# Two-layer gated cross-attention block on eight cores: earlier taps, more skewed tiles and spare products in the mixing stage

## The chip, the cores and the metric

The program runs on the eight cores of one Trainium2 chip (two dies, cores 0 to 3 and 4 to 7). Each core takes two of the 16 batch rows and never talks to another core. The metric is the device time of the slowest core, in microseconds (us).

## What is computed

The reference cut to what matters here. The change lies in the first line (the mixing stage) and, in six short places on TensorE, at its borders and at those of the last line.

```python
x = x + tanh(g_xattn[0]) * mix(ctx, layernorm(x), ssm_kernel, D)   # per batch row: 32 heads of 8 channels, length 512
x = x + tanh(g_ffn[0])   * moe_8_experts_top2(layernorm(x))        # plus shared expert
x = x + tanh(g_xattn[1]) * masked_attention(layernorm(x), ctx)     # 16 heads
x = x + tanh(g_ffn[1])   * four_expert_ffn(layernorm(x))           # rows dealt to experts in turn

def mix(k=v=ctx, q, taps, D):
    kv  = einsum('bhil,bhjl->bijhl', k, v)             # 8 x 8 products for each head and position
    y   = causal_convolution(kv, taps[h])              # by FFT in the reference
    out = y + kv * D[h]
    return einsum('bijhl,bhil->bjhl', out, q)
```

## The kernel before, in words

**Stages.** `program` runs four stages: mixing (`mix_phase`, L135 to L552), then, behind a barrier of all engines (L70), experts (`moe_phase`), attention (`attention_phase`) and the last feed-forward (`ffn_phase`). The three last overlap at their borders; mixing and experts do not, since the barrier stands between them.

**Mixing.** The convolution of head `h` is a product of a Toeplitz matrix with `kv`. The matrix is never stored: a DMA reads the zero-padded taps of the head from HBM with a step of one element from partition to partition, which lays a "skewed" tile of 128 x 512 in SBUF (256 KB, `mix_skew`, L202); TensorE multiplies its four 128 x 128 blocks into four widths of `kv` (`convolve`, L388). There are six skewed tiles (`SKEWS`, L139); head `h` reuses the tile of head `h` - 6, so SP waits for the convolution of `h` - 6 before it issues the load. All loads of taps come from `taps_pad` (L168), a copy in HBM that the kernel writes itself: GpSimd clears the margins of `pad` (L224, L225), SP loads the taps between them (L193), VectorE adds `D[h]` to the tap of lag 0 (L516), SP stores `pad` (L197) and waits for the store before the first skewed load.

**Per head.** Each of the 32 heads goes through these engines in order: TensorE `convolve(h)` into one of four PSUM banks `mix_psY` (L388); VectorE `gate(h)`, three products with the queries into one of four `mix_z` (L481, L483, L486); GpSimd adds the halves of `mix_z` into `mix_zs` (L284); VectorE `sums(h - 2)` reduces `mix_zs` (L495) and, after each fourth head, folds (L501); ScalarE copies the rest of the four heads' result to `mix_oc` (L360). GpSimd also makes the products `mix_kv` of the next group of four heads (L245, L247), and ScalarE their squares (L306). A bank of `mix_psY` and a buffer of `mix_z` come free when the head four back has been gated and added, so no engine can be more than about four heads in front of the next.

**Other work laid between the heads.** GpSimd does nine `split` pieces (L259 to L268: masks, context rows, attention weights) after the heads listed in `PIECES` (L141: 6, 9, 11, 13, 15, 18, 21, 24, 26). VectorE makes the low parts `gu_lo` of the first expert's weights after heads 10 to 13 (L531). ScalarE issues the loads of those weights (1.5 MB in four parts, L338) and of the context rows (1 MB, L341) ahead of its first group of heads, then makes the high parts `gu_hi` (L344) as they land, and only then copies the first group's result (L360). At the fourth group it loads the attention's weights `w_qkv` into a part of `gu_raw`, once all `gu_lo` are made (L356, L357), and at the fifth it makes `w_hi` (L366). SP loads the second expert's weights into `gu_raw` once all `w_lo` are made (L220). VectorE also normalises `x` ahead of the heads (L448 to L467), the first half of it after head 25 and the second after the last head.

**Around it.** TensorE turns the normalised rows ahead of the first head and after heads 1 and 2 (`turn`, L409), turns the finished rows back (L399), makes the key projections (L434) after the last head, and then the last two turns. In the experts stage its first work is the router's products (L764 to L766). At the end of the attention it turns `yT` back (L1366), after which `ffn_phase` turns its rows (L1621) and makes the gate products (L1614 to L1616).

## Time and profile before

| what | us |
|---|---|
| time, median of 3 runs | 431.31 |
| lowest and highest of the 3 | 412.88, 435.86 |
| the profiled execution's own time | 410.13 |
| its span on the slowest core (core 6) | 408.3 |
| spans of the eight cores | 399.1 to 408.3 |
| PE busy, DVE busy, ACT busy, POOL busy in the span | 361.3, 259.8, 181.5, 174.7 |

PE is TensorE, DVE is VectorE, ACT is ScalarE, POOL is GpSimd and SP is SyncE. The profile counts from the first to the last instruction of a core; the execution's own time has 1.83 us more outside the span. A busy TensorE need not be one that sets the pace: in the mixing stage it is kept busy by heads that other engines let through.

### The profile page before, as it was taken

Reading aid. Unit: us, or ns where it says so; the run is one execution under the profiler, and the core shown is the slowest. Engines: PE = TensorE matmul, PEld = TensorE weight load, DVE = VectorE, ACT = ScalarE, POOL = GpSimd, SP = SyncE. Lnnn points to the kernel's source line nnn. Section 1 sums busy time; section 2 is a strip of 40 time slices with the busy share of each in tenths; the row PEclk is TensorE's granted clock in tenths of the full one; section 3 lists DMA queues with packets and bytes.
Section 4 is the critical chain, followed back from the end, with each engine's and each line's share of the span. In section 5 each row is a group of like instructions: output and inputs, shape, how many; then the busy total and the mean of one; then the engine's idle time right before and its main releaser. Section 6 shows DMA issues by size and latency. Waiting matters only on the chain.

```text
span 408.3 us, 5312 instructions; the slowest of 8 cores (399.1 to 408.3 us)
## 1 busy us (share of the span) xinstructions
PE 361.3 (88%) x1696; PEld 259.4 (64%) x1696; DVE 259.8 (64%) x470; ACT 181.5 (44%) x322; POOL 174.7 (43%) x161
## 2 busy tenths in 40 slices
PE   0596979686999999999999799999999898869996
PEld 0495868575788888888888665445544443258784
DVE  3664879887723637074453779978777661587572
ACT  2262401035331443240340477876777575753470
POOL 4569699935701733031130374010440973353431
PEclk9997789898999999999999999999999998968999
DMA  6899996322675383620061364746457445182331
GB/s 153 179 213 248 245 247 138 88 120 79 199 271 176 80 224 109 214 96 1 2 173 53 121 168 137 227 116 178 125 139 168 138 108 190 34 303 87 132 141 53
DMA packets 25718, 59.95 MB, mean 147 GB/s; under 512 B 4701, under 2 KB 4957, under 8 KB 24919
## 3 DMA queue, kind: packets, MB, share of 16 engines
q1 hardware_dynamic: 23691, 54.66, 47.1%
q10 hardware_dynamic: 2000, 4.95, 4.0%
q8 instruction: 14, 0.23, 0.2%
q14 instruction: 13, 0.11, 0.1%
HBM read 50.23 MB, written 9.08 MB: 145 GB/s over the span
## 4 chain that ended last, share of the span: by engine, by line
PE 61%; DVE 6%; DMA 5%; ACT 1%; issue 1%; POOL 1%; ACTq 0%; DVEq 0%
PE att_psB L1381 7%; PE att_psS L1420 6%; PE att_psO L1340 5%; DMA att_qk<-att_mrow 5%; PE moe_psD L765 3%; PE moe_psD L764 3%; PE moe_psD L766 3%; PE moe_psU L764 3%; PE moe_psG L765 3%; PE moe_psG L764 3%; PE moe_psU L766 3%; PE moe_psU L765 3%; PE moe_psG L766 3%; DVE att_nmax L1454 2%; PE att_psS L1340 1%
## 5 line engine op out<-in xcount | busy, mean ns | idle before, releaser
L1454 DVE TENSOR_REDUCE att_nmax<-att_psS 128x1 f32<-128x512 f32 x128 | 79.6, 684 | 19.7 <-PE att_psS L1420 19.7
L1321 ACT ACTIVATE att_pt<-att_psB 128x512 f32<-128x512 f32 x128 | 69.2, 595 | 30.8 <-PE att_psB L1381 21.7
L388 PE MATMUL mix_psY<-mix_kv,mix_skew 128*128 128x288 f32 (+3 forms) x256 | 53.0, 371 | 11.5 <-DMA mix_skew<-taps_pad 4.3
L388 PEld LDWEIGHTS mix_psY<-mix_kv,mix_skew 128*128 128x128 f32 x256 | 47.0, 220 | 17.7 <-issue 6.3
L1420 PE MATMUL att_psS<-att_qk 128*128 128x512 f32 x128 | 55.6, 441 | 1.3 <-DVE att_nmax L1454 0.7
L1381 PE MATMUL att_psB<-att_qk 128*128 128x512 f32 x128 | 52.3, 418 | 4.1 <-DMA att_qk<-att_mrow 3.6
L666 POOL TENSOR_TENSOR moe_hid<-moe_hid,cwb 128x512 f32<-128x512 f32 x12 | 19.0, 1591 | 75.6 <-DVE moe_hid L892 54.2
L1420 PEld LDWEIGHTS att_psS<-att_qk 128*128 128x128 f32 x128 | 23.8, 187 | 32.5 <-DVE att_nmax L1454 27.2
L892 DVE TENSOR_TENSOR moe_hid<-moe_psU,moe_act_g 128x512 f32<-128x512 f32 x15 | 10.3, 690 | 50.1 <-issue 30.7
L284 POOL TENSOR_TENSOR mix_zs<-mix_z 128x352 f32<-128x352 f32 x32 | 30.6, 968 | 15.3 <-DVE mix_z L486 15.2
L722 ACT ACTIVATE moe_act_g<-moe_psG 128x512 f32<-128x512 f32 x15 | 8.9, 599 | 59.4 <-PE moe_psG L766 59.4
L1381 PEld LDWEIGHTS att_psB<-att_qk 128*128 128x128 f32 x128 | 24.0, 190 | 17.1 <-ACT att_pt L1321 8.6
L1340 PE MATMUL att_psO<-att_pt,att_va 128*32 128x512 f32 x224 | 29.6, 604 | 0.7 <-ACT att_pt L1321 0.5
L1541 POOL TENSOR_TENSOR ffn_dn_lo<-ffn_dn_raw,ffn_dn_hi 128x512 fp32r<-128x512 f32 x12 | 15.4, 1301 | 20.5 <-DVE ffn_xa L1714 7.8
L1227 POOL TENSOR_TENSOR att_yo<-att_osb,mbc 128x512 f32<-128x512 f32 x4 | 5.1, 1287 | 42.4 <-ACT att_osb L1280 25.0
L495 DVE TENSOR_REDUCE mix_psQ<-mix_zs 128x88 f32<-128x352 f32 x32 | 16.5, 518 | 7.0 <-POOL mix_zs L284 4.0
L481 DVE TENSOR_TENSOR mix_z<-mix_psY,mix_qq 128x256 f32<-128x256 f32 x32 | 13.3, 415 | 10.0 <-PE mix_psY L388 7.8
L765 PE MATMUL moe_psD<-moe_dn_lo,moe_h_hi 128*128 128x512 f32 x48 | 19.2, 399 | 0.0
L764 PE MATMUL moe_psD<-moe_dn_hi,moe_h_hi 128*128 128x512 f32 x48 | 18.9, 394 | 0.0
L766 PE MATMUL moe_psD<-moe_dn_hi,moe_h_lo 128*128 128x512 f32 x48 | 18.8, 392 | 0.0
L360 ACT ACTIVATE mix_oc<-mix_psQ 128x160 f32<-128x160 f32 x8 | 2.4, 301 | 34.6 <-DVE mix_oc L501 34.6
L1688 DVE TENSOR_TENSOR ffn_gu_lo<-ffn_gu_raw,ffn_gu_hi 128x1024 fp32r<-128x1024 f32 x12 | 14.9, 1277 | 0.4 <-ACT ffn_gu_hi L1556 0.3
(277 smaller groups left out, 821.2 us busy)
## 6 DMA issues: line engine op xcount, KB each, us to landing
mix_skew<-taps_pad SPq DMA_DIRECT2D x32, 256.0 KB, 6.3
att_qk<-att_lay SPq DMA_DIRECT2D x31, 208.0 KB
gu_raw<-in_moe_gu SPq DMA_DIRECT2D x4, 1536.0 KB, 7.4
ffn_gu_raw<-in_ffn_gu SPq DMA_DIRECT2D x16, 256.0 KB, 4.2
ffn_gu_raw<-in_ffn_gu SPq DMA_DIRECT2D x8, 512.0 KB, 5.6
moe_dn_raw<-in_moe_dn SPq DMA_DIRECT2D x5, 768.0 KB, 5.6
cwb<-cw_rows SPq DMA_DIRECT2D x12, 256.0 KB
att_lay<-moe_k_hi SPq DMA_DIRECT2D x8, 256.0 KB, 7.3
```

The costliest lines, as they stand in the source:

```text
L284: pool.tensor_tensor(zs[:, h % RING].rearrange("p l w s -> p l s w"), z[:, h % RING, :, 0:4, :], z[:, h % RING, :, 4:8, :], ALU.add).then_ ...
L388: mm = pe.matmul(psY[h % 4][:, lag * PAIRS:LB * PAIRS], skew[:, h % SKEWS, lag * P:(lag + 1) * P], kv[:, g % 2, h % QUAD, 0:LB - lag, :].r ...
L495: dve.tensor_reduce(o[g % 2][:, i], zs[:, h % RING], AX.X, ALU.add).then_inc(sum_ok, 1)
L666: pool.tensor_tensor(hid[:, j % 2, :], hid[:, j % 2, :], cwb[:, u % 2, c, :], ALU.mult).then_inc(hid2_ok, 1)
L764: pe.matmul(o, w_hi, x_hi, start=first, stop=False)
L765: pe.matmul(o, w_hi, x_lo, start=False, stop=False)
L766: return pe.matmul(o, w_lo, x_hi, start=False, stop=last)
L1321: act.activation(pt[:, e % PTS, k, j, :], psB[(8 * e + i) % 3][:], ACT.Exp).then_inc(exp_ok, 1)
L1340: mm = pe.matmul(psOut(g)[2 * HD * h:2 * HD * (h + 1), :], va[:, b, k, h0 + h, :], pt[:, (2 * g + h // 2) % PTS, k, h % 2, :], start=(k == ...
L1381: pe.matmul(psB[n % 3][:], room(e)[:, 1, j, k * P:(k + 1) * P], room(e)[:, 0, j, :], start=True, stop=True).then_inc(b_ok, 1)
L1420: pe.matmul(psS[n % 3][:], room(u)[:, 0, j, k * P:(k + 1) * P], room(u)[:, 1, j, :], start=True, stop=True).then_inc(s_ok, 1)
L1454: dve.tensor_reduce(nmax[:, u % 2, j, k:k + 1], psS[n % 3][:], AX.X, ALU.max, negate=True).then_inc(max_ok, 1)
```

## The change

Names and lines here are those of the changed kernel.

**Taps.** The padded taps come in from the host (`taps` is 32 x 640 now), so GpSimd clears nothing. Heads 0 to 3 (`DIRECT`) load their skewed tiles straight from this input; the later ones still from `taps_pad`. As the input lacks `D[h]`, VectorE adds it to the four tiles itself (`diagonal`, L556), with a flipped identity `flip` that GpSimd makes (L276 to L279) and a copy of `D` in every partition (`skips`, L202). There are ten skewed tiles in place of six.

**Order of the other work.** The nine pieces of GpSimd stand after other heads; the four `gu_lo` stand after heads 23, 24, 27 and 28; ScalarE issues the loads of context rows, attention weights and first expert's weights at its groups 1 to 4 and waits for them there; the attention's weights have a buffer of their own; the context's second and third parts are loaded by SP after heads 8 and 14 in place of 5 and 7.

**Spare products.** Results that nobody reads: ten 128 x 128 with the identity ahead of the first turn; three and six of 128 x 512 around the mixing's last two turns; three ahead of the attention's last turning back, six ahead of the last stage's first turn and three behind it.

```diff
-    SKEWS = 6
+    SKEWS = 10
+    DIRECT = 4
     HALF = MH // KC
-    PIECES = (6, 9, 11, 13, 15, 18, 21, 24, 26)
+    PIECES = (6, 9, 18, 20, 21, 22, 25, 27, 29)
+    LOWS = (23, 24, 27, 28)
...
+            def skewed(h, taps):
+
+                sp.dma_start(skew[:, h % SKEWS, :], bass.AP(tensor=taps.tensor, offset=h * PADW, ap=[[1, P], [1, L]])
+                             ).then_inc(skew_in[h % SKEWS], 16)
+
+            sp.dma_start(pad[:], d["taps"]).then_inc(taps_in, 16)
             sp.dma_start(skip[:], d["skip"]).then_inc(skip_in, 16)
-            sp.wait_ge(pad_zero, 2)
+            sp.dma_start(skips[:], d["skip_row"].broadcast_to((P, MH))).then_inc(skips_in, 16)
+            skewed(0, d["taps"])
             sp.wait_ge(pad_ok, 1)
             sp.dma_start(taps_pad, pad[:]).then_inc(pad_out, 16)
-            sp.wait_ge(pad_out, 16)
-            for h in range(MH):
+            for h in range(1, MH):
+                if h == DIRECT:
+                    sp.wait_ge(pad_out, 16)
                 if h >= SKEWS:
                     sp.wait_ge(conv_ok, h - SKEWS + 1)
...
-            sp.wait_ge(s["wlo_ok"], 3)
+            sp.wait_ge(s["gulo_ok"], LB)
             sp.dma_start(m["gu_raw"][:], d["moe_gu"][1]).then_inc(s["gu_in"], 16)
...
+                if g in (1, 2):
+                    act.dma_start(cr[:, g - 1], d["ctx_rows"][:, g - 1]).then_inc(cr_in[g - 1], 16)
+                if g == 2:
+                    act.dma_start(w_raw[:], d["w_qkv"]).then_inc(w_in, 16)
+                if g == 3:
+                    gate_load(0)
+                    gate_load(1)
+                    for b in range(BC):
+                        act.wait_ge(cr_in[b], 16)
+                        act.activation(cr_hi[:, b], cr[:, b], ACT.Copy).then_inc(chi_ok, 1)
                 if g == 4:
+                    gate_load(2)
+                    gate_load(3)
                     act.wait_ge(w_in, 16)
-                    act.activation(w_hi[:], w_raw, ACT.Copy).then_inc(whi_ok, 1)
+                    act.activation(w_hi[:], w_raw[:], ACT.Copy).then_inc(whi_ok, 1)
+                if g in (4, 5):
+                    gate_high(2 * g - 8)
+                    gate_high(2 * g - 7)
...
             pe.wait_ge(s["ident_ok"], 1)
+            for n in range(10):
+                pe.matmul(psO[0][:, 0:P], ident[:], ident[:], start=True, stop=True)
...
+            def spare(count):
+
+                for n in range(count):
+                    pe.matmul(psQ[0][:], w_hi[:, 1, n % KC, 0:P], cr_hi[:, 0, n % KC, :], start=True, stop=True)
+
+            pe.wait_ge(x1_ok, ROWT)
+            spare(3)
             for n in range(2, ROWT):
                 turn(ROWT + n, psZ[n], zt_ok, s["kraw_ok"], n - 1)
+            spare(6)
...
+            def diagonal(h):
+
+                if h == 0:
+                    dve.wait_ge(skips_in, 16)
+                    dve.wait_ge(flip_ok, 1)
+                dve.wait_ge(skew_in[h], 16)
+                dve.scalar_tensor_tensor(out=skew[:, h, 0:P], in0=flip[:], scalar=skips[:, h:h + 1], in1=skew[:, h, 0:P],
+                                         op0=ALU.mult, op1=ALU.add).then_inc(diag_ok, 1)
...
             outputs(GROUPS - 1, LB - 1)
             turn(GROUPS - 1)
+            ffn["spare"](pe, 3)
             pe.wait_ge(yT0_ok, 1)
...
+        spare(pe, 6)
         turn(0)
+        spare(pe, 3)
         gate(0)
...
+    def spare(pe, count):
+        pe.wait_ge(guhi_ok, LB)
+        weights = part("gu_hi", 0)
+        for n in range(count):
+            pe.matmul(psT[1][:], weights[:, n % LB, 0:P], weights[:, n % LB, 0:FI], start=True, stop=True)
```

**How the order moves.** First the queue of SP at the start of the program, before the change. `mix_pad` is the padded taps in SBUF, `taps_pad` their copy in HBM, `mix_cT` the context of eight heads.

```order
L193 DMA mix_pad<-in_taps 32x512
L194 DMA mix_skip<-in_skip 32x1
L197 DMA taps_pad<-mix_pad 32x640 [waits pad_ok,pad_zero]
L202 DMA mix_skew<-taps_pad 128x512 [waits pad_out]
L202 DMA mix_skew<-taps_pad 128x512 x2
L189 DMA mix_cT<-in_ctx_t 128x704
L202 DMA mix_skew<-taps_pad 128x512 x2
```

The same place after the change.

```order
L200 DMA mix_pad<-in_taps 32x640
L201 DMA mix_skip<-in_skip 32x1
L202 DMA mix_skips<-in_skip_row 128x32
L197 DMA mix_skew<-in_taps 128x512
L205 DMA taps_pad<-mix_pad 32x640 [waits pad_ok]
L197 DMA mix_skew<-in_taps 128x512 x2
L191 DMA mix_cT<-in_ctx_t 128x704
L197 DMA mix_skew<-in_taps 128x512
L197 DMA mix_skew<-taps_pad 128x512 [waits pad_out]
```

Four skewed loads no longer stand behind the store of `taps_pad`: the first stands ahead of it, three behind its issue.

Next ScalarE in the first groups of heads, before the change. `fold_ok` is VectorE's signal that four heads are folded, `gu0_in` and `cr_in` are landings of the first expert's weights and the context rows.

```order
L338 DMA gu_raw<-in_moe_gu 128x768 x4
L306 ACTIVATE mix_kv<-mix_cT 128x16x16 [waits conv_ok]
L341 DMA cwb<-in_ctx_rows 128x1024 x2
L344 ACTIVATE gu_hi<-gu_raw 128x768 [waits gu0_in0]
L344 ACTIVATE gu_hi<-gu_raw 128x768 [waits gu0_in1]
L344 ACTIVATE gu_hi<-gu_raw 128x768 [waits gu0_in2]
L344 ACTIVATE gu_hi<-gu_raw 128x768 [waits gu0_in3]
L360 ACTIVATE mix_oc<-mix_psQ 128x4x4x10 [waits fold_ok]
L363 ACTIVATE cr_hi<-cwb 128x1024 [waits cr_in0]
```

After the change, from the same squares on.

```order
L316 ACTIVATE mix_kv<-mix_cT 128x16x16 [waits conv_ok]
L369 ACTIVATE mix_oc<-mix_psQ 128x4x4x10 [waits fold_ok] x2
L371 DMA cwb<-in_ctx_rows 128x1024
L316 ACTIVATE mix_kv<-mix_cT 128x16x16 [waits conv_ok,c_in2]
L369 ACTIVATE mix_oc<-mix_psQ 128x4x4x10 [waits fold_ok]
L371 DMA cwb<-in_ctx_rows 128x1024
L373 DMA mix_w_raw<-in_w_qkv 128x1536
L316 ACTIVATE mix_kv<-mix_cT 128x16x16 [waits conv_ok]
L369 ACTIVATE mix_oc<-mix_psQ 128x4x4x10 [waits fold_ok]
L351 DMA gu_raw<-in_moe_gu 128x768 x2
L379 ACTIVATE cr_hi<-cwb 128x1024 [waits cr_in0]
L379 ACTIVATE cr_hi<-cwb 128x1024 [waits cr_in1]
```

The copies of the first four groups' results stand ahead of every wait for one of these loads, and 2.5 MB of loads have moved from ahead of the first group to groups 1 to 4.

Last VectorE between the two pairs of normalised rows, after the change.

```order
L500 TENSOR_SCALAR mix_xn<-x,mix_mv,mix_rstd 128x512
L556 SCALAR_TENSOR_TENSOR mix_skew<-mix_flip,mix_skips,mix_skew 128x128 [waits skew_in0,flip_ok,skips_in]
L556 SCALAR_TENSOR_TENSOR mix_skew<-mix_flip,mix_skips,mix_skew 128x128 [waits skew_in1]
L481 BN_STATS mix_stats<-x 128x6 [waits x_in1]
L481 BN_STATS mix_stats<-x 128x6 [waits x_in3]
```

The two additions of `D` and their waits for two skewed loads are new there; the statistics of the second pair stood right behind the first pair's rows.

## Rows read from the trace of the kernel before

**Rows 1.** Span and granted TensorE clock of cores.

```profile
core 0: 399.1 us, clock 0.973
...
core 6: 408.3 us, clock 0.957
```

**Rows 2.** Windows, core 6: busy PE, PEld, DVE, ACT, POOL; clock; DMA share; GB/s.

```profile
40.00:44.00 4.00, 4.00 (x14) 3.48 (x13) 1.47 (x3) 1.04 (x2) 0.64 (x1) 0.50 0.94 287
...
sum 30.00, PE 22.49 PEld 19.93 DVE 25.27 ACT 3.50 POOL 29.17; mean PE 7.50 PEld 6.64 DVE 8.42 ACT 1.17 POOL 9.72
```

**Rows 3.** Timeline of core 6, start of the mixing: start, us, instruction, idle before.

```profile
5.09 0.32 SPq L197 DMA_DIRECT2D taps_pad<-mix_pad  x1
9.89 1.94 PE L409 MATMUL mix_psQ<-ident,mix_xn 128*128 128x128 f32 x8 [9.89 <-DVE mix_xn L467]
9.97 1.30 SPq L202 DMA_DIRECT2D mix_skew<-taps_pad  x3
16.16 5.42 PE L388 MATMUL mix_psY<-mix_kv,mix_skew 128*128 128x288 f32 x16 [4.32 <-DMA mix_skew<-taps_pad]
19.08 0.42 DVE L481 TENSOR_TENSOR mix_z<-mix_psY,mix_qq 128x256 f32<-128x256 f32 x1 [2.09 <-issue]
25.71 0.42 DVE L481 TENSOR_TENSOR mix_z<-mix_psY,mix_qq 128x256 f32<-128x256 f32 x1
```

**Rows 4.** Timeline of core 6: gates of heads 9 and 13, a wait between.

```profile
33.12 0.41 DVE L481 TENSOR_TENSOR mix_z<-mix_psY,mix_qq 128x256 f32<-128x256 f32 x1
...
42.53 0.53 DVE L495 TENSOR_REDUCE mix_psQ<-mix_zs 128x88 f32<-128x352 f32 x1 [2.91 <-ACT mix_oc L360]
48.62 0.41 DVE L481 TENSOR_TENSOR mix_z<-mix_psY,mix_qq 128x256 f32<-128x256 f32 x1
```

**Rows 5.** Waits of ACT in the first 110 us; landing of the skewed loads.

```profile
ACT gu_hi L344 <- DMA gu_raw<-in_moe_gu: 8.1, 4, 4.6
DMA to landing us min/median/max: 4.3/6.3/14.2
```

**Rows 6.** Groups of POOL, then DVE, core 6, 16 to 90 us.

```profile
L284 POOL TENSOR_TENSOR mix_zs<-mix_z 128x352 f32<-128x352 f32 x32 | 30.6, 968 | 15.3 <-DVE mix_z L486 15.2
L245 POOL TENSOR_TENSOR mix_kv<-mix_cT 128x768 f32<-128x768 f32 x6 | 9.9, 1653 | 0.0
L265 POOL TENSOR_TENSOR cr_lo<-cwb,cr_hi 128x512 fp32r<-128x512 f32 x4 | 5.1, 1266 | 0.0
...
L247 POOL TENSOR_TENSOR mix_kv<-mix_cT 128x128 f32<-128x128 f32 x6 | 3.5, 588 | 0.0
...
L495 DVE TENSOR_REDUCE mix_psQ<-mix_zs 128x88 f32<-128x352 f32 x32 | 16.5, 518 | 7.0 <-POOL mix_zs L284 4.0 <-ACT mix_oc L360 2.9
L531 DVE TENSOR_TENSOR gu_lo<-gu_raw,gu_hi 128x768 fp32r<-128x768 f32 x4 | 4.5, 1132 | 0.0
```

**Rows 7.** First and last gate of core 6, then core 0; core 0's fourth and fourteenth.

```profile
L481 DVE TENSOR_TENSOR mix_z<-mix_psY,mix_qq x32: 407/415/425, 19.1 to 84.0; 128x256 f32<-128x256 f32 x32
L481 DVE TENSOR_TENSOR mix_z<-mix_psY,mix_qq x32: 349/415/427, 16.7 to 78.1; 128x256 f32<-128x256 f32 x32
20.79 0.41 DVE L481 TENSOR_TENSOR mix_z<-mix_psY,mix_qq 128x256 f32<-128x256 f32 x1
42.80 0.41 DVE L481 TENSOR_TENSOR mix_z<-mix_psY,mix_qq 128x256 f32<-128x256 f32 x1
```

**Rows 8.** First instruction of the experts stage: core 6's timeline, core 0's query.

```profile
96.04 0.15 POOL L646 MEMSET moe_lower<- 128x64 f32 x1 [4.34 <-POOLq L70]
L646 POOL MEMSET moe_lower<- x1: 152/152/152, 90.1 to 90.1; 128x64 f32 x1
```

**Rows 9.** Windows of core 6 with a low clock, columns as in rows 2.

```profile
96.50:100.00 3.50, 3.50 (x10) 2.71 (x9) 2.98 (x2) 3.39 (x6) 3.50 (x4) 0.52 0.68 228
365.10:370.10 5.00, 4.96 (x12) 3.88 (x13) 4.43 (x7) 1.46 (x2) 1.80 (x2) 0.54 0.18 70
361.70:365.10 3.40, 1.11 (x4) 0.71 (x4) 3.16 (x8) 1.15 (x2) 1.97 (x3) 0.50 1.02 417
```

49 lines of the change are left out of this document (24 added, 25 removed).

## Prediction

> **What bounds the kernel now.** I read the cores first, then the windows, then the timeline and the waits of the first 100 us. The slowest core is 6; core 0 ends 9.2 us sooner at about the same clock [rows 1]. The reader is to see that nearly all of it is made in the mixing: core 6 begins its experts stage at 96.04 us, core 0 at 90.1 [rows 8]. What follows takes 408.3 - 96.0 = 312.3 us on core 6 and 309.0 on core 0. A barrier stands between, so whatever the mixing saves moves all that follows, and the chip's time is that of its slowest core.
>
> Within the mixing the windows show three stretches. At the start TensorE waits for the first skewed tile: SP issues the store of the taps at 5.09, the first skewed load only at 9.97, and the first convolution starts at 16.16 after 4.32 us of idle on that load [rows 3]. VectorE is free earlier: it gates head 0 at 19.08 after 2.09 us of idle [rows 3]. In the middle the DMA engines are full (share 0.94, 287 GB/s) while POOL has 0.64 us of work in 4 and VectorE 1.47 [rows 2]: from the gate of head 9 to that of head 13, four heads, pass 48.62 - 33.12 = 15.5 us [rows 4]. ScalarE is held there by the weights it asked for (8.1 us in four waits), and behind it VectorE waits 2.91 us for ScalarE's copy of the first group [rows 4, 5]. From 50 to 80 us POOL is busy 29.17 of 30 us and VectorE 25.27 [rows 2]: there POOL sets the pace.
>
> **The start.** Skewed load 0 leaves SP fourth in its queue instead of behind the store. At roughly 0.4 us an issue (the third of [rows 3] takes 1.30 for three) that is at about 2.2 us; with the median landing of 6.3 us [rows 5] it is there at 8.5, before the first turns end at 9.89 + 1.94 = 11.83 [rows 3]. So the first convolution starts near 12, 4.2 us sooner. The first gate can't gain that: VectorE is free at 19.08 - 2.09 = 16.99, and now makes four `diagonal` additions first. The trace has no such operation; a gate's part on twice the columns takes 0.41 [rows 7] and `gu_lo`, two SBUF inputs of 768 columns, 1.13 [rows 6], so each costs from 0 to 0.41, and I take 0.3, as it is near the smaller row: 1.2 us. The second one waits for skewed load 1, issued behind the store at about 5.5; with the median landing it is there at 11.8, and I take 0.5 us of wait on the path (0 with the shortest landing, 4.3; 8 us with the longest, 14.2, which would also hold the second pair of rows and TensorE's turns). First gate: 16.99 + 1.2, near 18.2. But TensorE then has a few heads ready. Before, heads 0 to 3 took 25.71 - 19.08 = 6.6 us [rows 3]; core 0, whose tiles come sooner, took 20.79 - 16.7 = 4.1 [rows 7]. With less, 3 to 4 us, the fourth gate falls at about 21.5, 4.2 us sooner than on core 6 and 0.7 later than on core 0.
>
> **The middle.** With ten tiles SP asks for a head's taps ten heads ahead, and 2.5 MB of other loads stand behind the first groups. If no load is late, ten heads (3 to 13) are set by POOL: 10 additions of 0.97, three pairs of `mix_kv` products of 1.65 + 0.59, and two pieces of 1.27 (the nearest row, of `cr_lo`), 9.7 + 6.7 + 2.5 = 18.9 us [rows 6]. VectorE's own work is less. POOL starts this without a backlog and the gates run up to four heads ahead of it, so at most 18.9 passes; at least 12.4, ten heads at the pace of heads 3 to 9, where (33.12 - 25.71) / 6 = 1.24 us passed a head [rows 3, 4]. I take 17.5, near POOL's end: the fourteenth gate at 39.0. Core 6 has it at 48.62 [rows 4], core 0 at 42.80 [rows 7].
>
> **The rest of the heads.** From that gate to the last, core 6 takes 84.0 - 48.6 = 35.4 us, core 0 78.1 - 42.8 = 35.3 [rows 4, 7]. It is the same on both although they differ by 6 us in time and in what DMA does meanwhile, which is POOL's pace. POOL's work in it does not change: the same seven pieces stand there, only later. What is new is VectorE's four `gu_lo`, 4.5 us [rows 6], moved from the stall to heads 23 to 28, where VectorE has 30 - 25.27 = 4.7 us idle in 30 [rows 2]. Cost from 0 to 4.5; I take 1.5, since the idle is just as large as the work. Last gate: 39.0 + 35.4 + 1.5 = 75.9.
>
> On this a rule of the Trainium skill speaks against the change. A `gu_lo` of VectorE reads two SBUF tiles, as do POOL's additions, and its mean here is 1.13 us [rows 6]. By "SBUF — State Buffer", section "SBUF: two separate sides", VectorE and GpSimd share one pair of ports as an exclusive lock, and who comes second is blocked for the whole instruction. By that all 4.5 us are POOL's loss and the sum below is 3 us higher; it stands as a rival.
>
> **The tail and the rest.** From the last gate to the experts stage pass 96.0 - 84.0 = 12.0 us on core 6 and 90.1 - 78.1 = 12.0 on core 0 [rows 7, 8]. The nine spare products there lie in TensorE's idle time ahead of the last turns and behind them; at 0.2 to 0.25 us each at full clock the six last take 1.4 us beside VectorE's last low parts. Cost 0, at most 0.5. The experts stage starts at 75.9 + 12.0, about 88, on every core, since each is now held by the same engines. The slowest core then ends at 88 + 312.3 = 400.3, if core 6 keeps the longest rest; with 309.0 it would be 397.
>
> **The clock.** Two stretches run at half clock after idle or thin work: 3.5 us at 0.52 at the start of the experts stage, 5.0 us at 0.54 with the first gate products of the last stage [rows 9]. At full clock they would take 1.7 and 2.3 us less. The spare products in front of them either keep the clock or not. If not, six spare products in the last stage stand ahead of its first turn at half clock, 6 x 0.43 = 2.6 us (512 columns at 1.2 GHz, 0.43 each), against about 1 us of TensorE's idle before that turn: 1.6 us lost. In all from -4.0 to +1.6; I take -1.5, a little over the experts' part. The ten small ones at the program's start end long before 9.89 and cost nothing; the clock is at full there anyway.
>
> **The sum.** 88 + 312.3 - 1.5 = 398.8 us of span; with the 1.83 outside it 400.6 us, against 410.1 of the profiled execution: 9.5 us less, 2.3%. The median of the three runs shown is 431.31 and the lowest 412.88, 5% and 0.7% above the profiled execution; the gain is the same in all, and a median may fall on either level.
>
> **Rivals.**
> (a) *POOL alone bounds, all covers hold.* POOL's work beside the heads is 30.6 + 9.9 + 5.1 + 3.5 us and five more pieces at 1.27, 55.5 us [rows 6]. Without a gap from its first addition at 19 it ends at 74.5, the last gate stands some 1 us ahead, at 73.5, the experts stage starts at 85.5, and both half-clock stretches go: 85.5 + 309.0 to 312.3 - 4.0 + 1.8 is 392 to 396, so 394. For it: POOL's 29.17 of 30. Against: VectorE is nearly as full, and the two wait for each other through four buffers.
> (b) *The gain is small, as core 0 already has most of it.* Core 0 had neither the late start nor as long a stall. If the DMA engines stay the bound in the middle, since the bytes are the same (DMA share 0.94), the change lifts core 6 only to core 0's level: experts at 90 to 91, and 90.5 + 312.3 + 0.5 + 1.8 = 405. A page agrees with its premise: "DMA: Bandwidth & Descriptors", section "Issuing engines are not separate DMA queues", says that loads from all issuers share the same 16 engines; the sum stands without it. Against: the skewed loads, the only ones the path needs there, now come first.
> (c) *The port's lock.* POOL loses all of `gu_lo`'s 4.5 us: 403.6.
> (d) *Slower: ScalarE waits three times.* At groups 3, 4 and 5 ScalarE now waits for context rows, `w_qkv` and first expert's weights, with copies and squares of the heads queued behind it. If each wait is a full longest landing, 14.2 [rows 5], less the 7.4 us between groups (four heads at 35.4 / 18), each costs 6.8, together 20.5 us: 400.6 + 20.5 = 421. It decides from the point where the three together exceed 17.7 us (the 9.5 gained and 2% more). For it: the 8.1 us that such waits took before. Against: two of the three are asked for a group or two ahead.
> (e) *The direct taps don't come early:* skewed load 1 takes the longest landing and holds VectorE and with it the second pair of rows: 5 to 8 us of the start are gone, 406 to 408.
>
> **How the numbers follow.** A measurement of this kernel can tell about 2% (8.2 us) from no change. Chances: forecast 0.42, with its own range 397 to 403; (a) 0.22; (b) 0.18; (c) 0.08; (e) 0.05; (d) 0.05. Faster by over 2% means below 401.9: (a) and most of the forecast, 0.38 of 0.42, 0.60 in all. Slower by over 2%: (d), 0.05. The rest, 0.35, is within 2%. The low end is 392, just under (a). The high end holds (b), (c) and (e) up to 408; the shown runs of one kernel spread from 412.88 to 435.86, and 400.6 x 431.31 / 412.88 = 418.5, so a median that falls on the upper level lies there. I set it at 419.
>
> **What would show it right or wrong.** Right: the first convolution near 12 us and the first gate near 18 on all cores, the fourteenth gate at 37 to 41, the last at 73 to 78, the experts stage at 85 to 90 on all cores within 2 us of each other; ScalarE's waits for loads in the first 60 us mostly gone; POOL over 90% busy from about 22 us on; the clock at full in the first 4 us of the experts stage. Wrong: a gap of over 3 us between two gates in the first 40 us, a wait of VectorE for skewed load 1 of over 2 us, a stall of ScalarE at groups 3 to 5 behind which VectorE waits, or an experts stage that starts after 90. It would also be wrong if the mixing gains as said and the later stages give it back, since I move them as one block.

## The result and the profile after

| | before | after |
|---|---|---|
| time, median (us) | 431.92 (410.16 to 445.17) | 408.99 (405.62 to 436.77) |
| runs | 17 | 17 |
| profiled execution's own time | 410.1 | 407.7 |
| span of the slowest core | 408.3 (core 6) | 405.6 (core 4) |

The ratio of after to before is 0.9908, 95% interval [0.9879, 0.9937]. It is taken over the executions in which no core's clock was lowered late in the program: most executions of before and one of after had such cores, so the two medians are not comparable, three runs below have no ratio, and where a profile below is of such an execution the lowering sets in at 108 us or later, behind the mixing. So the kernel is 0.9% faster, some 3.8 us, where the prediction said 2.3%. The change does most of what it says in the middle of the mixing, and loses at the start.

The spans and clocks of two cores after [rows 1]:

```profile
core 4: 405.6 us, clock 0.956
...
core 7: 397.3 us, clock 0.974
```

I read five moments in every core: the gates of heads 0, 3, 13 and 31 and the first instruction of the experts stage. The table holds the means over the eight cores of each kernel's profiled execution; the second column is the start of the statistics of the second row tile of `x`. Single cores lie up to 2 us from the mean at gate 0 and, in before, up to 4 us at gate 13, so I use differences of means. How far means can be trusted is seen in the five kernels whose start has the same loads and additions (no_direct, nd_six, nd_short_low, nd_tail, nd_low_tail): they agree within 0.45 us at gate 0 and 0.55 at gate 3. A smaller difference at the start says nothing. The kernels below `after` are the experiments.

| kernel | x tile 2 | gate 0 | gate 3 | 3 to 13 | 13 to 31 | 31 to experts | experts start |
|---|---|---|---|---|---|---|---|
| before | 6.54 | 17.75 | 23.86 | 22.2 | 35.6 | 12.0 | 93.65 |
| after | 8.30 | 22.18 | 26.40 | 14.85 | 38.0 | 12.6 | 91.92 |
| no_direct | 6.66 | 18.26 | 24.19 | 14.85 | 37.3 | 13.1 | 89.51 |
| diag_late | 8.34 | 23.0 | 29.47 | 14.8 | 37.9 | 13.0 | 95.21 |
| only_direct | 7.82 | 21.36 | 25.73 | 21.8 | 35.3 | 12.0 | 94.9 |
| no_spare | 7.93 | 21.94 | 26.78 | 14.86 | 38.0 | 12.7 | 92.34 |
| nd_six | 6.61 | 18.11 | 24.22 | 14.84 | 39.7 | 12.35 | 91.09 |
| ten_only | 6.86 | 18.27 | 24.10 | 23.8 | 36.15 | 12.0 | 96.12 |
| nd_short_low | 6.74 | 18.39 | 24.66 | 14.85 | 35.15 | 12.4 | 87.04 |
| nd_tail | 6.54 | 18.12 | 24.19 | 14.85 | 38.05 | 12.6 | 89.71 |
| nd_low_tail | 6.63 | 17.95 | 24.11 | 14.85 | 36.4 | 16.3 | 91.7 |
| no_diag | 8.17 | 20.07 | 22.62 | 14.9 | 38.0 | 12.7 | 88.24 |
| x_first | 8.67 | 22.91 | 27.54 | 14.84 | 37.75 | 12.7 | 92.81 |
| nd_skips | 9.32 | 20.29 | 26.06 | 14.84 | 37.7 | 12.7 | 91.3 |
| loads_only | 8.18 | 19.05 | 21.74 | 14.9 | 37.5 | 13.4 | 87.53 |
| skips_wide | 6.69 | 21.28 | 25.54 | 14.86 | 37.7 | 12.7 | 90.76 |
| wide_order | 6.92 | 19.52 | 25.81 | 14.85 | 38.2 | 13.3 | 92.12 |

The start of the slowest core after, its timeline (start, us, instruction, idle before it), answers to [rows 3]:

```profile
2.19 0.43 SPq L197 DMA_DIRECT2D mix_skew<-in_taps  x1
3.57 0.33 SPq L205 DMA_DIRECT2D taps_pad<-mix_pad  x1
3.94 1.72 SPq L197 DMA_DIRECT2D mix_skew<-in_taps  x2
4.83 0.69 DVE L481 BATCH_NORM_STATS2 mix_stats<-x 128x6 f32<-128x512 f32 x1 [1.29 <-DMA x<-in_x]
9.73 0.69 DVE L481 BATCH_NORM_STATS2 mix_stats<-x 128x6 f32<-128x512 f32 x1 [4.20 <-DMA x<-in_x]
12.87 1.97 PE L432 MATMUL mix_psQ<-ident,mix_xn 128*128 128x128 f32 x8 [7.19 <-DVE mix_xn L500]
13.21 0.94 DVE L556 SCALAR_TENSOR_TENSOR mix_skew<-mix_flip,mix_skips,mix_skew 128x128 f32<-128x128 f32 x1
14.63 4.72 PE L411 MATMUL mix_psY<-mix_kv,mix_skew 128*128 128x288 f32 x16
16.45 0.35 DVE L556 SCALAR_TENSOR_TENSOR mix_skew<-mix_flip,mix_skips,mix_skew 128x128 f32<-128x128 f32 x1 [2.30 <-DMA mix_skew<-in_taps]
16.72 1.28 DVE L481 BATCH_NORM_STATS2 mix_stats<-x 128x6 f32<-128x512 f32 x2
19.24 3.28 DVE L500 TENSOR_SCALAR mix_xn<-x,mix_mv,mix_rstd 128x512 f32<-128x512 f32 x2 [0.81 <-POOL mix_rstd L259]
24.04 0.35 DVE L514 TENSOR_TENSOR mix_z<-mix_psY,mix_qq 128x256 f32<-128x256 f32 x1
```

The reader is to see three things. Skewed load 0 leaves at 2.19 as predicted, and the first convolution comes 1.5 us sooner than on core 6 before. VectorE's second statistics wait 4.20 us for a row tile of `x`, a wait that I had not priced. And the second `diagonal` waits 2.30 us for skewed load 1, with the second pair's statistics, its roots and its 3.28 us of normalising behind it. So the first gate stands at 24.04, and 19.08 before.

A fourth thing comes behind it. While TensorE waits for the additions it idles, and from 22.04 to 28.86 us core 4 is granted half clock. Columns as in [rows 2]; core 4, then core 5, the one core of after at full clock there:

```profile
22.00:28.80 6.80, 5.88 (x20) 5.25 (x21) 4.75 (x15) 2.42 (x4) 3.00 (x4) 0.50 0.95 229
22.00:28.80 6.80, 5.75 (x37) 5.36 (x38) 6.55 (x22) 4.98 (x10) 4.07 (x6) 1.00 0.98 259
```

From gate 0 to gate 3 core 5 takes 2.77 us, the seven others 4.0 to 5.0. Before, all eight cores are at full clock from 8 to 30 us.

Fourth and fourteenth gate of the same core, then the first and last, answering to [rows 4, 7]:

```profile
29.08 0.42 DVE L514 TENSOR_TENSOR mix_z<-mix_psY,mix_qq 128x256 f32<-128x256 f32 x1 [0.46 <-PE mix_psY L411]
...
43.93 0.42 DVE L514 TENSOR_TENSOR mix_z<-mix_psY,mix_qq 128x256 f32<-128x256 f32 x1
L514 DVE TENSOR_TENSOR mix_z<-mix_psY,mix_qq x32: 350/414/425, 24.0 to 81.9; 128x256 f32<-128x256 f32 x32
```

The windows of the same core and stretches as [rows 2], then of the half-clock tail and the two stretches that answer to [rows 9]; columns as there:

```profile
40.00:44.00 4.00, 4.00 (x26) 3.69 (x25) 2.91 (x10) 0.11 (x1) 4.00 (x5) 1.00 0.35 122
50.00:80.00 30.00, 24.18 (x122) 20.99 (x121) 27.93 (x70) 8.39 (x12) 27.89 (x26) 0.83 0.69 198
83.40:86.50 3.10, 3.10 (x9) 2.30 (x8) 1.16 (x3) 0.88 (x2) 0.61 (x1) 0.51 0.83 346
95.50:99.00 3.50, 3.37 (x15) 2.83 (x16) 2.57 (x2) 3.37 (x6) 3.42 (x4) 1.00 0.66 225
364.10:369.10 5.00, 4.98 (x23) 4.08 (x24) 4.84 (x8) 3.45 (x5) 1.80 (x2) 1.00 0.34 143
```

In the middle POOL is now busy 4.00 of 4 us, where it had 0.64. The experts' and the last stage's first products run at full clock, 0.52 and 0.54 before; in the tail a new stretch at 0.51 has come up.

ScalarE's waits for loads after, with their sum, number and longest, answer to [rows 5]; then groups of 16 to 90 us, to [rows 6]:

```profile
ACT gu_hi L356 <- DMA gu_raw<-in_moe_gu: 2.5, 2, 2.1
...
ACT w_hi L384 <- DMA mix_w_raw<-in_w_qkv: 1.5, 1, 1.5
...
ACT cr_hi L379 <- DMA cwb<-in_ctx_rows: 0.5, 1, 0.5
```

```profile
L294 POOL TENSOR_TENSOR mix_zs<-mix_z 128x352 f32<-128x352 f32 x32 | 31.1, 988 | 6.8 <-DVE mix_z L519 6.8
...
L251 POOL TENSOR_TENSOR mix_kv<-mix_cT 128x768 f32<-128x768 f32 x7 | 10.7, 1531 | 0.0
L577 DVE TENSOR_TENSOR gu_lo<-gu_raw,gu_hi 128x768 fp32r<-128x768 f32 x4 | 5.7, 1429 | 0.0
...
L274 POOL TENSOR_TENSOR w_lo<-mix_w_raw,w_hi 128x512 fp32r<-128x512 f32 x3 | 4.7, 1570 | 0.0
```

The end of the mixing on that core [rows 8], its timeline:

```profile
80.94 1.26 POOL L274 TENSOR_TENSOR w_lo<-mix_w_raw,w_hi 128x512 fp32r<-128x512 f32 x1
...
82.30 0.47 PE L459 MATMUL mix_psY<-cr_hi,w_hi 128*128 128x512 f32 x1 [1.80 <-issue]
...
92.56 1.62 PE L464 MATMUL mix_psQ<-cr_hi,w_hi 128*128 128x512 f32 x6
...
95.44 0.15 POOL L692 MEMSET moe_lower<- 128x64 f32 x1 [4.39 <-POOLq L70]
```

The key projections need the last `w_lo`, which now comes after head 29. TensorE idles 1.80 us, then runs at half clock. Only cores 4 and 6 get that half clock: their tail takes 13.58 us, that of the other six 12.36 to 12.38, where before has 12.0 on every core.

### The profile page after: what moved, and what is told of

The parts are those of the page before. It is cut to its first block, busy times and chain, and to the rows that moved or that the text cites. A ratio compares the mean times of both kernels' runs of the same rounds, so it can differ in the third digit from the quotient of the medians.

```text
span 405.6 us, 5403 instructions; the slowest of 8 cores (397.3 to 405.6 us)
## 1 busy us (share of the span) xinstructions
PE 366.1 (90%) x1737; PEld 263.9 (65%) x1737; DVE 262.7 (65%) x474; ACT 182.0 (45%) x322; POOL 174.7 (43%) x161
## 4 chain that ended last, share of the span: by engine, by line
PE 57%; DVE 7%; DMA 6%; POOL 3%; issue 2%; ACT 2%; ACTq 0%; DVEq 0%; POOLq 0%
PE att_psB L1427 6%; PE att_psS L1466 6%; DMA att_qk<-att_mrow 6%; PE att_psO L1386 5%; PE moe_psD L811 3%; PE moe_psD L810 3%; PE moe_psD L812 3%; PE moe_psG L811 3%; PE moe_psG L810 3%; PE moe_psU L812 3%; PE moe_psG L812 3%; PE moe_psU L811 3%; PE moe_psU L810 3%; DVE att_nmax L1501 2%; POOL cwb L701 2%
## 5 line engine op out<-in xcount | busy, mean ns | idle before, releaser
L411 PE MATMUL mix_psY<-mix_kv,mix_skew 128*128 128x288 f32 (+3 forms) x256 | 51.6, 364 | 6.1 <-DMA mix_skew<-taps_pad 2.2
L411 PEld LDWEIGHTS mix_psY<-mix_kv,mix_skew 128*128 128x128 f32 x256 | 45.9, 216 | 12.0 <-issue 4.0
L1466 PEld LDWEIGHTS att_psS<-att_qk 128*128 128x128 f32 x128 | 23.8, 187 | 32.4 <-DVE att_nmax L1501 27.2
L1427 PEld LDWEIGHTS att_psB<-att_qk 128*128 128x128 f32 x128 | 23.8, 188 | 16.1 <-ACT att_pt L1367 7.7
L1743 DVE TENSOR_TENSOR ffn_gu_lo<-ffn_gu_raw,ffn_gu_hi 128x1024 fp32r<-128x1024 f32 x12 | 14.9, 1278 | 0.4 <-ACT ffn_gu_hi L1603 0.3
L925 DVE TENSOR_TENSOR moe_gu_lo<-gu_raw,moe_gu_hi 128x768 fp32r<-128x768 f32 x8 | 13.4, 1718 | 2.1 <-ACT moe_gu_hi L728 2.1
```

The source lines that it names most:

```text
L411: mm = pe.matmul(psY[h % 4][:, lag * PAIRS:LB * PAIRS], skew[:, h % SKEWS, lag * P:(lag + 1) * P], kv[:, g % 2, h % QUAD, 0:LB - lag, :].r ...
L1427: pe.matmul(psB[n % 3][:], room(e)[:, 1, j, k * P:(k + 1) * P], room(e)[:, 0, j, :], start=True, stop=True).then_inc(b_ok, 1)
L1466: pe.matmul(psS[n % 3][:], room(u)[:, 0, j, k * P:(k + 1) * P], room(u)[:, 1, j, :], start=True, stop=True).then_inc(s_ok, 1)
```

## The experiments

Theory 1, formed from this profile: the four direct loads with what they bring (VectorE's additions and their wait, more DMA work beside `x`) cost the start 2 to 4 us, and everything else of the change gains. The rival: the start doesn't matter, and the later stages give the gain back.

**no_direct**: after, with all taps through the store.

```diff
-    DIRECT = 4
+    DIRECT = 0
...
-            sp.dma_start(skips[:], ...)
-            skewed(0, d["taps"])
...
-            diagonal(0)
-            diagonal(1)
...
-            for h in range(2, DIRECT):
-                diagonal(h)
```

> The changed kernel with the direct taps undone: all 32 skewed tiles come from taps_pad behind its store, no diagonal additions; ten tiles, the moved loads and pieces and the spare products stay. In the changed kernel the first gate stands at 22.2 us (mean of the cores, 17.7 before) and the fourth at 26.4 (23.9 before). Theory 1: the four direct loads and the two additions between the pairs of rows cost that (skewed load 0 delays the second row tile of x, VectorE then waits for skewed load 1 ahead of the second pair's statistics). Then here the first gate is back at 17 to 18.5, the fourth at 22 to 24, the middle stays 14 to 15.5 us from fourth to fourteenth gate, and the experts stage starts 2.5 to 4 us sooner than in the changed kernel, near 88.5 in the mean; time 2 to 4 us below the changed kernel's. Rival 2: the late start comes from elsewhere in the change (the added products and memsets at the start, more loads in the queue); then the first gate stays above 21 and the time does not fall. Rival 3: the start is not on the path, since the DMA engines bound the middle; then the first gate is early but the fourteenth stays near 41.2 and the time too.

Measured: 406.03 us (404.89 to 408.95), ratio 0.9789 [0.9735, 0.9842], better than either kernel. First gate 18.26, 3.9 us sooner than after; the middle is the same 14.85 and the experts stage starts 2.4 sooner. Theory 1 holds: the direct loads take away more than half of what the rest gains. Two of its numbers are missed by a little: the fourth gate stands at 24.19 (22 to 24 expected) and the experts stage gains 2.4 us (2.5 to 4).

**diag_late**: after, with all four additions behind the second pair's normalisation.

```diff
-            diagonal(0)
-            diagonal(1)
             statistics(1)
             normalise(1)
-            for h in range(2, DIRECT):
+            for h in range(DIRECT):
                 diagonal(h)
```

> The changed kernel with the additions for heads 0 and 1 moved behind the second pair of rows, where those for heads 2 and 3 stand; the direct loads stay. Theory 1 splits the late start in two: the second row tile of x lands later (its statistics at 8.4 us in the mean, 6.5 before), and VectorE's wait for skewed load 1 (1.6 to 3.1 us a core, plus two additions). Only the second part goes here: first gate at 18.5 to 20, fourth at 22.5 to 24.5, experts stage 1.5 to 3.5 us sooner than in the changed kernel. If it was the landing of x alone, the first gate stays above 21.

Measured: 425.81 us (410.67 to 438.11), ratio 0.9915 [0.9861, 0.9968]. First gate 23.0, missed by 3 us or more. The first convolution now stands behind all of VectorE's start (19.16 on core 1), so TensorE is no longer in front. Since the run moves the addition for head 0 as well as that for head 1, it can't tell what the wait for load 1 alone costs. Its experts stage starts 3.3 us behind that of after; the ratios, with intervals that overlap, don't show it.

**no_spare**: after without its spare products (all six `spare` calls and the ten products with the identity left out).

> The changed kernel without its spare products. Theory 1: they keep the clock but only the last stage turns that into time: the experts stage starts at the same time as in the changed kernel (within 0.5 us), its first products run at half clock, the router's result comes 0.4 us later and nothing behind it is later; the last stage from its first gate product to the end takes 42.9 us as before in place of 41.4. Time 1 to 2 us above the changed kernel's. Rival 2: the ten products at the program's start or those at the mixing's end stand in the way; then the time falls or the first gate comes sooner.

Measured: 412.19 us (409.62 to 440.99), ratio 0.9937 [0.9890, 0.9984]. The experts stage starts at the same time within the scatter of single cores. From the first gate product of the last stage to the end pass 42.7 us in the mean, 41.4 after and 42.9 before: about 1.3 us come from the clock there. From the experts' start to the attention's first maximum pass 142.0 us against 141.9 after and 141.7 before: the full clock at the experts' start gives nothing that can be seen in what follows. The ratios differ by 0.3% with intervals that overlap. The ten products at the start do not hold the clock: from 8 to 20 us the cores of no_spare are granted 0.94 to 1.00 and those of after 0.57 to 1.00. The first gate shows no price of it (21.94 and 22.18).

**only_direct**: before, with the padded input, the four direct loads, `skips`, `flip` and the `diagonal` calls, and nothing else of the change.

> The kernel before with the direct taps alone: padded input, four direct loads, four additions; six tiles, the old order of loads and pieces, no spare products. Theory 1: the first gate comes 3.5 to 5 us later than before (21 to 23), and the experts stage 1 to 4 us later, less than the start since the middle there is bound by loads; time 0 to 1% above before. Rival 3 (start not on the path): experts stage as before, 93.6, time as before. If the direct taps help, as the prediction had it, the first gate is at 18 and the time below before.

Measured: 413.26 us (410.42 to 443.29), ratio 0.9986 [0.9942, 1.0029]. First gate 3.6 us later than before, the fourth 1.9, the experts stage 1.25. This is the loss of no_direct against after seen from the other side, smaller (1.25 us where it was 2.4) and not visible in the time.

**nd_six and ten_only**: what in the other loads' order and what in the ten tiles makes the middle short.

```diff
 nd_six, against no_direct
-    SKEWS = 10
+    SKEWS = 6
 ten_only, against before
-    SKEWS = 6
+    SKEWS = 10
```

> The kernel after without its direct loads (all taps through the store, as in no_direct), with six skewed tiles in place of ten; the moved loads of ScalarE, the moved pieces and the spare products stay. In no_direct ten heads from the 4th gate to the 14th take 14.85 us on every core (20.0 to 24 before). Theory 1 (the middle is short because the 2.5 MB of context rows and weights no longer stand between the skewed loads, and the depth of ten tiles matters little): 15 to 16 us, experts stage within 1 us of no_direct's mean 89.5, time within 0.5% of it. Theory 2 (a load asked for six heads ahead still comes late, so the ten tiles are what matters): the stretch stays at 18 us or more and the experts stage starts at 92 or later, time 409 or more.

> The kernel before with ten skewed tiles in place of six and nothing else. Theory 1: the other loads of ScalarE still share the 16 DMA engines with the skewed ones, and ten skewed loads asked for at once put even more bytes ahead of the context rows and the first expert's weights; the stretch from the 4th to the 14th gate stays at 19 to 23 us (VectorE still waits behind ScalarE's gu_hi), and the time is the one before within 0.5%. Theory 2: the depth alone brings the stretch to 15 to 17 us and the time 1 to 1.5% down.

Measured: nd_six 408.11 us (405.77 to 418.11), ratio 0.9873 [0.9801, 0.9944]; ten_only 415.10 (412.57 to 420.88), ratio 1.0043 [1.0005, 1.0082]. The middle is 14.84 with six tiles and 23.8 with ten tiles and the old order. So the ten tiles are not needed for the short middle; what makes it is what nd_six keeps, the moved loads and with them `gu_lo`, which VectorE now makes in the next stretch. (Of POOL's pieces two lie in the middle in both kernels.) No run takes the two apart. An estimate: in before `gu_lo` fills 3.6 us of VectorE's middle in the mean, and in after VectorE idles only 1.9 of the 14.85 us, so of the 7.4 us that the middle gains about 1.7 need `gu_lo` out of the way and the rest is the loads. Without the moved loads ten tiles cost: ScalarE's and VectorE's waits of ten_only, core 4, against 8.1 and 2.91 on core 6 in [rows 4, 5]. The 23.8 us lie above the 19 to 23 that its Theory 1 gave.

```profile
ACT gu_hi L344 <- DMA gu_raw<-in_moe_gu: 8.1, 4, 3.9
DVE mix_psQ L495 <- ACT mix_oc L360: 6.4, 1, 6.4
```

But nd_six needs 39.7 us for the rest of the heads, where the moved loads now stand, 2.3 more than no_direct: its core 6 waits for late skewed loads.

```profile
PE mix_psY L408 <- DMA mix_skew<-taps_pad: 7.5, 6, 4.1
```

The tiles' depth is what pays for the loads there. nd_six's start of the experts stage, 1.6 us behind no_direct, and its ratio, 0.8% above, are outside what Theory 1 had said (within 1 us and 0.5%).

**nd_short_low**: no_direct with VectorE's four `gu_lo` cut to 16 of 768 columns (the rest zeros).

```diff
-dve.tensor_tensor(m["gu_lo"][:, k, :], m["gu_raw"][:, k, :], m["gu_hi"][:, k, :], ALU.subtract)
+dve.tensor_tensor(m["gu_lo"][:, k, 0:16], m["gu_raw"][:, k, 0:16], m["gu_hi"][:, k, 0:16], ALU.subtract)
```

> no_direct with VectorE's four gu_lo subtractions cut from 768 to 16 columns (the other columns stay at zero, cleared by VectorE ahead of its first work), so the low parts of the first expert's weights are left out. In no_direct the stretch from the 14th gate to the last takes 37.3 us, against 35.3 before. Theory 1 (the four subtractions, 5.7 us at 1.43 each, cost that stretch what it lost, as VectorE and POOL are both nearly full there): 35.3 us or a little less, the experts stage 2 us sooner than no_direct's 89.5. Theory 2 (what it lost comes from the pieces w_lo at 1.7 to 2.0 us each, slowed by DMA or by their place, not by gu_lo): 37 us, as in no_direct.

Measured: 404.50 us (404.03 to 405.74), ratio 0.9811 [0.9752, 0.9869]. From the fourteenth to the last gate pass 35.15 us, 37.3 in no_direct and 35.6 before; the experts stage starts at 87.04, 2.5 sooner. The four `gu_lo` are what that stretch lost against no_direct. The time does not show it (0.9811 against 0.9789, intervals that overlap): from the attention's first maximum to the last stage's first gate product this profile has 127.6 us in the mean, no_direct's 126.3, and why is open.

**nd_tail**: no_direct with the last three pieces of POOL sooner.

```diff
-    PIECES = (6, 9, 18, 20, 21, 22, 25, 27, 29)
+    PIECES = (6, 9, 18, 20, 21, 22, 24, 25, 26)
```

> no_direct with the last three pieces of POOL (w_lo) after heads 24, 25 and 26 in place of 25, 27 and 29. In no_direct 13.1 us pass from the last gate to the experts stage (12.0 before): the last w_lo holds the key projections, TensorE idles and runs at half clock after it. Theory 1: the tail goes back to about 12.0, the last gate stays within 0.5 us, the experts stage starts about 1 us sooner (88.5) and the time is 0.2% below no_direct's ratio of 0.979. Rival: three pieces in a row hold VectorE's gates through the four buffers, the last gate comes 1 us later, and nothing is left of it.

Measured: 407.33 us (405.56 to 422.76), ratio 0.9854 [0.9803, 0.9905]. The tail is 0.5 us shorter and the heads 0.75 longer. The rival was right: nothing is left. Its tail is 12.05 to 12.07 us on the three cores at full clock there and 12.95 on the five at half clock, so the late `w_lo` is worth 0.3 us and the half clock behind it 0.9.

**nd_low_tail**: no_direct with `gu_lo` behind the heads, two by POOL behind its last addition, two by VectorE ahead of `add_rows(1)`.

```diff
+            for k in (2, 3):
+                gu_low(dve, k)
             add_rows(1)
...
+            for k in (0, 1):
+                gu_low(pool, k)
             roots(3)
```

> no_direct with the four gu_lo subtractions taken out of the heads: two by POOL behind its last addition, where POOL is busy 4.4 of 14 us, two by VectorE ahead of add_rows(1), where it waited 2.4 us for TensorE. The SP load of the second expert's weights leaves later by as much. Leaving them out altogether brought the experts stage 2.5 us forward (87.0 against 89.5) and the time to 404.5 from 406.0. Theory 1: 1.5 to 2.5 us of that are kept, experts stage at 87 to 88.5, ratio to before 0.974 to 0.978. Rival: POOL's root for the last rows waits behind its two subtractions, or the second expert's weights come late in the experts stage, and the time is no_direct's or above.

Measured: 407.93 us (407.14 to 408.81), ratio 0.9860 [0.9813, 0.9906]. The heads end 1.0 us sooner (0.9 in their stretch) and the tail takes 16.3 us, 3.2 more. The two engines' subtractions stand in each other's way (timeline of core 4):

```profile
79.17 4.36 POOL L194 TENSOR_TENSOR gu_lo<-gu_raw,gu_hi 128x768 fp32r<-128x768 f32 x2
...
80.09 4.25 DVE L194 TENSOR_TENSOR gu_lo<-gu_raw,gu_hi 128x768 fp32r<-128x768 f32 x2
...
88.58 1.22 PE L434 MATMUL mix_psY<-ident,mix_xn 128*128 128x128 f32 x8 [2.02 <-DVE mix_xn L502]
...
89.45 2.91 PE L466 MATMUL mix_psQ<-cr_hi,w_hi 128*128 128x512 f32 x6
```

The four last from 79.17 to 84.34, 5.17 us. One after the other, at 1.13 each for VectorE [rows 6] and about 1.53 for POOL (its group of `mix_kv` products of 768 columns after), they would take 5.3. So they ran in turns and not side by side. The six spare products behind them take 2.91 us, 1.62 after: TensorE had idled, they run at half clock, and they end at 92.36, after VectorE's last low part at 91.19. There the spare products hold the barrier.

**no_diag**: after without the additions of `D` and TensorE's waits for them, so the first four heads lack `D`.

```diff
-            diagonal(0)
-            diagonal(1)
...
-            for h in range(2, DIRECT):
-                diagonal(h)
...
-                if h < DIRECT:
-                    pe.wait_ge(diag_ok, h + 1)
```

> The kernel after with its four direct loads but without the four additions of D by VectorE and without TensorE's waits for them, so that the first four heads of each batch row lack the term D. Theory 1a (VectorE's wait for skewed load 1 and its additions hold the second pair of rows; x's rows landing late matters little): VectorE normalises the second pair 2 to 3 us sooner than in after and the first gate comes at 18.5 to 19.5 in the mean over the cores (22.2 in after, 18.3 without direct loads). Theory 1b (the direct loads take the DMA engines from x's rows and from the context, and VectorE's wait only covers part of the same time): the first gate stays at 20 or later. Experts stage 2 to 3 us sooner than after's 91.9 under 1a, less than 1.5 us sooner under 1b.

Measured: 404.81 us (403.92 to 424.34), ratio 0.9778 [0.9717, 0.9840]. First gate 20.07, as 1b had it (20 or later); experts stage 3.7 us sooner than after, which is 1a's side and more. The additions and their wait are 2.1 us of the first gate. What stands in front of it now, 1.8 us behind no_direct, are the row tiles of `x` again, the third and fourth (core 4):

```profile
10.64 0.69 DVE L479 BATCH_NORM_STATS2 mix_stats<-x 128x6 f32<-128x512 f32 x1 [0.31 <-DMA x<-in_x]
12.71 0.69 DVE L479 BATCH_NORM_STATS2 mix_stats<-x 128x6 f32<-128x512 f32 x1 [1.37 <-DMA x<-in_x]
14.64 3.28 DVE L498 TENSOR_SCALAR mix_xn<-x,mix_mv,mix_rstd 128x512 f32<-128x512 f32 x2 [0.81 <-POOL mix_rstd L259]
```

The fourth tile lands at 13.8 us in the mean, at 9.7 in no_direct. The fourth gate comes at 22.62, 1.6 sooner than without direct loads: TensorE's lead that the prediction counted on is there when nothing stands in front of it. All cores are at full clock there, and gate 0 to gate 3 takes 2.55 us on each.

**x_first**: diag_late with SP waiting for the last row tile of `x` before any direct load.

```diff
+            sp.wait_ge(x_in[order[3]], 16)
+            for h in range(MH):
```

> The kernel after with SP issuing the four direct loads only once the last of x's rows has landed (the taps' store goes ahead of them), and with all four additions behind the normalisation of the second pair, as in diag_late. Theory 1b (DMA competition): x's rows land as they did before, the second pair's statistics are done 3 us sooner than in diag_late (first gate at 22 to 23.4 there), and the first gate comes at 19 to 20.5; no sooner than without direct loads (18.3), since the skewed loads now leave no sooner than behind the store. Theory 1a: what costs is VectorE's additions and TensorE's waits for them, and the first gate stays at 21 or later.

Measured: 409.42 us (407.20 to 410.96), ratio 0.9893 [0.9834, 0.9951]. First gate 22.91, so 1b missed. And the second row tile still came late, at 8.67, though on core 4 the first direct load leaves only at 12.27:

```profile
9.73 0.69 DVE L481 BATCH_NORM_STATS2 mix_stats<-x 128x6 f32<-128x512 f32 x1 [4.04 <-DMA x<-in_x]
...
12.27 1.30 SPq L197 DMA_DIRECT2D mix_skew<-in_taps  x3
```

Not the direct loads delay the second tile here. What every kernel with a late second tile had in common so far was `skips`, the load that reads the 128 bytes of `D` once for each partition.

**nd_skips and loads_only**: no_direct with that load alone, and no_diag without it.

```diff
 nd_skips, against no_direct
             sp.dma_start(skip[:], d["skip"]).then_inc(skip_in, 16)
+            sp.dma_start(skips[:], d["skip_row"].broadcast_to((P, MH))).then_inc(skips_in, 16)
 loads_only, against no_diag
-            sp.dma_start(skips[:], d["skip_row"].broadcast_to((P, MH))).then_inc(skips_in, 16)
```

> no_direct (all taps through the store) with one load more, the copy of D into all 128 partitions (skips, 16 KB, 128 reads of the same 128 bytes), issued behind skip as in after; nobody reads it. In every kernel without this load the second row tile of x is in by 6.5 to 6.8 us (mean start of its statistics over the cores), in every kernel with it only by 7.8 to 8.7, also in x_first, where no direct load is on its way before 12 us. Theory 3 (this small load is what delays x's rows, the taps' store and the context): second statistics at 7.8 to 8.7, the first gate at 19.5 to 20.5 against 18.3, experts stage 1 us or more behind no_direct's 89.5. Rival: it needs the 256 KB skewed loads as well, and the second statistics stay at 6.6 and the first gate at 18.3.

> no_diag (direct loads, no additions of D, so the first four heads lack it) without the load of skips. Theory 3: second statistics back at 6.6 and the first gate at 18.3 to 18.8 in the mean (20.1 in no_diag), the fourth at about 21, experts stage near 87. Rival (the direct loads themselves, 1 MB, delay x's rows): first gate at 19.5 or later, as in no_diag.

Measured: nd_skips 408.13 us (405.47 to 421.39), ratio 0.9849 [0.9796, 0.9901]; second tile 9.32 (7.8 to 8.7 expected), first gate 20.29, experts stage 1.8 us behind no_direct. That is a load of 16 KB that nobody reads. Landing of the loads of the first 12 us, core 4, in no_direct and then in nd_skips (KB each, median us):

```profile
x<-in_x ACTq DMA_DIRECT2D x4, 256.0 KB, 5.3
mix_skew<-taps_pad SPq DMA_DIRECT2D x4, 256.0 KB, 5.8
mix_cT<-in_ctx_t ACTq DMA_DIRECT2D x1, 352.0 KB, 5.6
```

```profile
x<-in_x ACTq DMA_DIRECT2D x4, 256.0 KB, 7.7
mix_cT<-in_ctx_t ACTq DMA_DIRECT2D x1, 352.0 KB, 8.1
...
mix_skips<-in_skip_row SPq DMA_DIRECT2D x1, 16.0 KB, 7.5
```

loads_only: 419.37 us (416.47 to 422.67), no ratio. Second tile 8.18, first gate 19.05, fourth 21.74. Theory 3 said 6.6 for the tile and missed. One thing moved besides: without `skips` in SP's queue skewed load 0 leaves at 1.72 us, just ahead of the second row tile (1.74), where in after it leaves at 2.18, behind it. At the first gate the direct loads cost 0.8 us, `skips` on top of them 1.0, and alone 2.0.

**skips_wide and wide_order**: `skips` from an input that holds `D` for each partition; then also another order of the additions.

```diff
-            sp.dma_start(skips[:], d["skip_row"].broadcast_to((P, MH))).then_inc(skips_in, 16)
+            sp.dma_start(skips[:], d["skip_row"]).then_inc(skips_in, 16)
 wide_order, besides
-            diagonal(0)
-            diagonal(1)
             statistics(1)
+            diagonal(0)
             normalise(1)
-            for h in range(2, DIRECT):
+            for h in range(1, DIRECT):
```

> The kernel after with skips loaded from an input that holds D once for each partition (the same 128 packets of 128 bytes, from 128 different places of HBM), in place of 128 reads of one place. If it is the one address that makes the load slow and holds the others up: skips lands in 2 to 3 us instead of 5 to 6.6, second statistics at 6.6, first gate 1.5 to 2 us sooner than in after (near 20.5). If it is the number of small packets: no change, first gate at 22.

> skips_wide with another order of VectorE's additions: the first between the statistics and the normalisation of the second pair (where VectorE waits 0.8 us for POOL), the other three behind that normalisation, so no wait for skewed load 1 stands ahead of the second pair. If both costs found so far go (the skips load and VectorE's wait): first gate at 18.5 to 20, fourth at 22.5 to 23.5 (24.2 in no_direct), experts stage at 88 to 89 and a ratio of 0.975 to 0.98. If the copy of D stays slow: first gate at 20 to 21.5 and nothing gained on no_direct.

Measured: skips_wide 423.99 us (407.39 to 427.29), wide_order 421.26 (408.93 to 424.20), no ratios. In skips_wide the same packets from 128 places let the second tile in at 6.69 and land in 4.4 us in the mean (2 to 3 expected), against 5.5 after. So it is the one address, not the packets' size. With skewed load 0 leaving behind the second tile, the direct loads don't delay that tile at all; they delay the fourth, which lands at 12.2 us here, at 9.7 in no_direct, 11.9 in nd_skips and 14.3 after. The first gate gains 0.9 us only (1.5 to 2 expected), as VectorE's wait for load 1 stays. wide_order takes that wait out too: first gate 19.52, but the fourth at 25.81, since heads 1 to 3 now stand behind additions that come after the normalisation; the fourth gate (22.5 to 23.5 expected) and the experts stage (88 to 89) are missed by 2.3 and 3.1 us. No order of VectorE's work that I ran beats loading nothing directly.

## Why the prediction was wrong

**The start is the step that failed.** The prediction had the first gate "near 18.2" and the fourth at 21.5; they stand at 22.2 and 26.4 in the mean. The first convolution came at 12.95 in the mean, near the 12 forecast; what stood between it and the gates was wrong. The prediction took "0.5 us of wait on the path" for skewed load 1, and left the rows of `x` where they were. VectorE's wait for that load was 2.4 us in the mean, one of the signs that the prediction had named for being wrong. The runs give these terms at the fourth gate, in the means: without direct loads 24.19; the direct loads alone gain 2.45 (loads_only, 21.74), the copy of `D` beside them costs 0.9 (no_diag, 22.62), the additions and their waits 3.8 (after, 26.40). Of these 3.8, 2.1 stand at the first gate; the other 1.7 come between gates 0 and 3, where TensorE, which had idled behind the additions, runs at half clock on seven cores; core 5, at full clock, loses 0.2 there, so about 1.5 of them go with the clock. That is read from one execution's cores, as no run changes the clock alone. The prediction had the clock "at full there anyway". The prediction's sign for the first was right and TensorE did build its lead. The second it had not seen at all: it counted the 16 KB load as one more issue on SP. The third it had priced at 1.2 + 0.5. The bound of 8 us stood in the text, with what it would hold up; I put the value near its lower end, by a median landing of 6.3 us [rows 5], although these loads now leave beside the row tiles of `x` and the context; on core 4 load 1 left at 3.94 and let VectorE go on at 16.45, 12.5 us later.

**The middle** was predicted at 17.5 and took 14.85 on every core, a gain 2.65 us larger. POOL's work was counted with ten additions, two pieces and three pairs of products from the fourth gate on. The trace of core 4 has nine additions, two pieces and two pairs there, 14.95 us, without a gap. The third pair, 2.0 us, is not saved: it lies behind the fourteenth gate, where after has four pairs and before three. So "POOL's work in it does not change", said of the next stretch, was wrong too. The cause was right in kind (no load late); of the two reasons that the prediction named together, nd_six and ten_only show that the ten tiles made nothing of it there. That `gu_lo` had left the middle is a third, which it counted only as a cost elsewhere.

**The rest of the heads**: 35.4 + 1.5 predicted, 38.0 measured. nd_short_low shows what `gu_lo` costs there, 2.2 us instead of 1.5; the remaining 0.7 between no_direct and after were not taken apart. Of rival (c), the port: the rows bear its mechanism out. In nd_low_tail four subtractions of two engines ran in turns, and a row after shows VectorE's smallest operation of this kind, 32 columns, held for 1.50 us from 49.93, beside a POOL product that ran from 49.80 to 51.33:

```profile
49.80 1.53 POOL L251 TENSOR_TENSOR mix_kv<-mix_cT 128x768 f32<-128x768 f32 x1
49.93 1.50 DVE L581 TENSOR_TENSOR r_lo<-mix_r_raw,r_hi 128x32 fp32r<-128x32 f32 x1
```

By the Trainium skill, "SBUF — State Buffer", section "SBUF: two separate sides", the pair of ports is an exclusive lock for the whole instruction; these rows agree. Its price here is at most these 2.2 us and not the 4.5 that the rival took; that VectorE's idle time took in the rest is likely, but no run shows it.

**The tail**: 12.0 predicted, 12.6 measured in the mean and 13.6 on the slowest core. I had counted the spare products there and not the pieces. `w_lo` after head 29 is 0.3 us of it (nd_tail); the rest is the half clock that two cores get behind TensorE's idle time, 1.2 us on each. The spare products are not the cause: no_spare has the same 13.6 us on two cores.

**The sum of the mixing.** Against the forecast of 88: +4.9 at the fourth gate, -2.65 in the middle, +1.1 in the rest, +0.6 in the tail, together +3.95; measured 91.92 in the mean. That every core would start its experts stage within 2 us of the others did not come: they start from 89.8 to 95.4, with the spread of the fourth gate (25.06 to 29.08).

**The rest.** Predicted 312.3 - 1.5 = 310.8; measured 310.2 on core 4 and 313.7 on core 0, which ends just as late (405.5) though it started at 91.8. The clock came at full in both stretches as predicted, and gave 1.3 to 1.5 us, but only in the last stage: "a little over the experts' part" had the place wrong. In the means the part behind the experts' start takes 309.9 us before and 309.6 after; from the attention's first maximum to the last stage's first gate product pass 125.2 us before and 126.2 after, against the gain. Over the kernels at full speed there this part lies between 125.2 and 127.6, and I did not find whether the difference is the change's doing.

**The rivals.** The result lies next to (e), 406 to 408, to which I gave 0.05. Its mechanism was half of it: skewed load 1 holds VectorE, with 2.3 us of wait on core 4, and with the late rows of `x` beside it. That (e)'s number fits so well is luck: the fourth gate is 4.9 us late and not 5 to 8, the rest of the heads and the tail lost 1.7 that it doesn't have, and the middle gave 2.65 back. (a), POOL alone, holds for the middle, where POOL has no gap. (d) did not come (its 7.4 us between groups are 7.9 by its own division, four heads at 35.4 / 18, which makes 420 of its 421): ScalarE waits 4.5 us for the moved loads and VectorE never behind them. Of (b) the premise failed in the middle, since the DMA share in 40 to 44 us fell from 0.94 to 0.35.

## What to carry to other kernels

An early load buys nothing for the engine that has to touch its data in program order: put the wait where the engine is idle, or don't make it. When several loads move, take the change apart: here the middle gained 7.4 us by the order of the big loads and of `gu_lo`, and the early taps gave back more than half of what the rest had gained (0.9908 with them, 0.9789 without). Before adding a small load, ask what it reads: 128 reads of one address cost the first gate 2.0 us alone, four loads of 256 KB each 0.8. And where a change makes TensorE wait, read the granted clock behind the wait: at the start it went with about 1.5 us beside the 2.1 of additions and wait.

## What I had not expected of the hardware

A load of 16 KB whose 128 packets read the same 128 bytes took 4.5 to 7.5 us to land in nd_skips and moved the second row tile of `x` from 6.66 to 9.32 us in the mean; from 128 different places it landed in 3.9 to 4.8 us (skips_wide) and the tile was in at 6.69. Why one address is slow, no run here shows. Small two-input operations of VectorE on SBUF that start beside an instruction of POOL's last as long as that one still runs: 1.50 us for 32 columns, and in nd_short_low, core 4, 0.79 us for 16 columns, which take 0.17 where POOL's instruction is just ending:

```profile
57.82 0.17 DVE L572 TENSOR_TENSOR gu_lo<-gu_raw,gu_hi 128x16 fp32r<-128x16 f32 x1
...
58.79 1.26 POOL L268 TENSOR_TENSOR cr_lo<-cwb,cr_hi 128x512 fp32r<-128x512 f32 x1
59.30 0.79 DVE L572 TENSOR_TENSOR gu_lo<-gu_raw,gu_hi 128x16 fp32r<-128x16 f32 x1
```

And products put in to keep the clock up can hold a barrier once they themselves run at half clock: 2.91 us for six in nd_low_tail, 1.62 after.
